# Attention scores from float16 pairs of q and k, in place of float32 products

**Profile.** How to read it: one execution, slowest core, us unless ns; L and a number is a source line. 1 busy time by engine, 2 the same in 40 slices (tenths; PEclk the granted TensorE clock), 3 DMA queues, 4 the chain that set the end, 5 groups by cost and what they waited for, 6 DMA issues and landing times.

```text
span 654.3 us, 27659 instructions
## 1 busy us (share of the span) xinstructions
PE 521.0 (80%) x11284; PEld 371.5 (57%) x11285; DVE 415.1 (63%) x1144; ACT 270.3 (41%) x482; POOL 184.4 (28%) x273
## 2 busy tenths in 40 slices
PE   2489999999999999999999999994741077677760
PEld 1245666666666677666776777763641066565650
DVE  5557777777566666667665666546657255566662
ACT  1033343343344444444565665645410044444440
POOL 4511121121112122121111111002487623444450
PEclk9999999999999999999999999998655577787795
DMA  9801111111122222221111111100011111111119
GB/s 284 293 31 39 51 60 36 48 56 38 52 70 81 76 77 72 72 73 59 61 59 60 60 60 60 61 25 1 22 36 44 32 44 45 45 45 48 48 40 256
DMA packets 56168, 44.58 MB, mean 68 GB/s; under 512 B 6704, under 2 KB 53552, under 8 KB 55840
## 3 DMA queue, kind: packets, MB, share of 16 engines
q1 hardware_dynamic: 53536, 34.66, 17.7%
q0 software_dynamic: 2272, 4.67, 2.1%
q10 hardware_dynamic: 288, 4.19, 1.5%
HBM read 14.64 MB, written 16.28 MB: 47 GB/s over the span
## 4 chain that ended last, share of the span: by engine, by line
PE 58%; issue 10%; DVE 9%; POOL 8%; DMA 8%; SPq 4%; ACT 3%; POOLq 0%; DVEq 0%; ACTq 0%
PE psum L842 18%; PE psum L905 8%; POOL slots L395 6%; PE psum L891 6%; PE psum L962 5%; DMA apart<-qkT 5%; PE psum L849 5%; DVE mrow L567 3%; PE psum L970 3%; SPq L303 2%; PE psum L1067 2%; PE psum L954 2%; PE psum L922 2%; PE psum L1052 1%; PE psum L931 1%
## 5 line engine op out<-in xcount | busy, mean ns | idle before, releaser
L567 DVE TENSOR_REDUCE mrow<-psum 128x16 bf16<-128x1024 f32 x96 | 117.4, 1223 | 111.4 <-PE psum L842 110.9
L430 ACT ACTIVATE probT<-psum 128x1024 f32<-128x1024 f32 x96 | 98.3, 1024 | 104.7 <-PE psum L891 104.7
L842 PE MATMUL psum<-apart,qkT 32*64 32x256 f32 x3072 | 135.3, 403 | 6.5 <-DMA apart<-qkT 2.5
L891 PEld LDWEIGHTS psum<-own,mrow 64*64 64x64 bf16 x3072 | 55.9, 107 | 37.3 <-issue 37.3
L364 POOL TENSOR_TENSOR veps<-mom,eps 128x2 f32<-128x2 f32 x48 | 9.7, 203 | 218.2 <-DVE mom L598 218.2
L842 PEld LDWEIGHTS psum<-apart,qkT 32*64 32x64 f32 x3072 | 46.5, 131 | 43.3 <-issue 24.3
L905 PEld LDWEIGHTS psum<-probT,vb 128*18 128x18 f32 x3072 | 45.0, 97 | 38.5 <-issue 36.6
L891 PE MATMUL psum<-own,mrow 64*64 64x64 bf16 x3072 | 66.6, 194 | 0.0
L905 PE MATMUL psum<-probT,vb 128*18 128x64 f32 x3072 | 61.6, 221 | 1.7 <-ACT probT L430 1.7
L1041 PE MATMUL psum<-consts,xs 128*128 128x128 f32 x39 | 13.2, 339 | 52.3 <-DMA xs<-slots 27.7
L377 POOL TENSOR_TENSOR x<-x,rows 128x256 f32<-128x256 f32 (+1 forms) x32 | 24.3, 759 | 101.7 <-DVE xn L637 99.7
(11 more groups left out here) (135 smaller groups left out, 1004.3 us busy)
## 6 DMA issues: line engine op xcount, KB each, us to landing
apart<-qkT SPq DMA_DIRECT2D x192, 64.0 KB, 1.9
slots<-zero SPq DMA_DIRECT2D x48, 193.5 KB, 3.0
w<-in_w ACTq DMA_DIRECT2D x2, 2048.0 KB, 13.3
xs<-slots SPq DMA_DIRECT2D x39, 64.5 KB, 1.8
ctxT<-in_ctx SPq DMA_DIRECT2D x16, 128.0 KB, 2.7
y<-results SPq DMA_DIRECT2D x4, 512.0 KB, 6.1
out_x<-y SPq DMA_DIRECT2D x4, 512.0 KB, 4.9
results<-ys,result_row POOLq DMA_INDIRECT x39
```

The lines of the kernel that those rows point to most:

```text
L430: nc.scalar.activation(probT[:, t, :], kq_ps, ACT.Exp, scale=SCALE).then_inc(a_exp, 1)
L567: nc.vector.tensor_reduce(mrow[:, t, :], qk_ps.rearrange("p (h s) -> p h s", h=HEADS), AX.X, ALU.max).then_inc(d_max, 1)
L842: last = mm(ps[64 * b:64 * b + 64, bank * 512 + later * 256:bank * 512 + later * 256 + 256], qkT[of, par, which, tok(t, b)], apart[of, par ...
L891: last = mm(kq_ps[of, h * SEQ:(h + 1) * SEQ], mrow[of, t, h:h + 1].broadcast_to([64, SEQ]), own[of, :], start=False, stop=True, skip_group ...
```

**Starting point.**

- median of 3 runs: 659.75 us (658.82 to 661.55)
- profiled execution: its own time, its span: 656.2 us, 654.3 us
- busy over the span: PE, VectorE, ScalarE, GpSimd: 521.0, 415.1, 270.3, 184.4 us
- granted TensorE clock, 0 to 440 us; 440 us to the end: 1.00; 0.72
- score products (line 842), busy, instructions: 135.3 us, 3072
- the shift (line 891), busy, instructions: 66.6 us, 3072
- line 842's idle time before it: 6.5 us, of which 2.5 for the transfers to `apart`
- transfers to `apart`: count, KB each, issue to landing: 192, 64.0 KB, 1.9 us
- one step in layer 1 (shift of one unit at 250.16 to that of the next at 258.15): 8.0 us
- one step in layer 0 (score block at 120.44 to the same at 130.25): 9.8 us

**Reference program.**

```python
x = x + attn(layernorm(x))              # rope, alibi, softmax(q k^T / sqrt(8) + alibi) v, projection
x = x + cross_attn(layernorm(x), ctx)   # q from x, k and v from ctx, with biases
x = x + msa(layernorm1(x)); x = x + moe(layernorm2(x))   # top-1 of 8 experts, width 512
```

**Patch.** q and k are scaled by 16 (in the weights, the biases, the ALiBi selector and the exponential's scale) and split into a large float16 part, made by ScalarE, and a small one, the rest, made by VectorE. The four transfers of a unit now carry 128 partitions each and put, for each slot, the four combinations large-large, large-small, small-large and small-small of one head into 32 rows (8 channels x 4), for q and k alike; `apart` needs no zeros any more, so its clearing goes. A block of products, four matmuls of 256 float32 columns with a 32 x 64 stationary operand before (two instructions each), becomes 16 matmuls of 64 float16 columns. In layer 0 rope's sum goes to a float32 buffer first and the split follows, ScalarE's part behind the transposed input, VectorE's behind the normalised output of another unit. In layers 1 and 2 both parts are read from PSUM. The transfer that clears the slots goes ahead of the four. `w1_parts` gets memory of its own. The projections for k now come first.

```diff
-        qkT = sb("qkT", [P, 2, 2, COLS])
-        apart = sb("apart", [P, 2, 2, SLOTS, COLS])
+        qk32 = sb("qk32", [P, 2 * COLS])
+        split = sb("split", [P, 2, 4, COLS], F16)
+        apart = sb("apart", [P, 2, SLOTS, 2, COLS], F16)
...
-        w1_parts = apart[:, :, :, :, :].rearrange("p a i h c -> p (a i h c)").bitcast(F16)
+        w1_parts = whole("w1_parts", [P, 2 * EXPERTS * HID], F16)
...
             def step(N, G, F, C, V, B, O, par):          # SyncE
+                if F is not None and F.least > 1:
+                    sp.wait_ge(p_s, 2 * F.n - 1)
+                if N is not None:
+                    sp.dma_start(cleared[N.n], zero[:, None, :].broadcast_to([P, CLEAR, DIM + 1])).then_inc(zeroed, 16)
                 if F is not None:
                     f = F.n
-                    sp.wait_ge(a_qk if F.layer else d_qk, f + 1 - (UNITS if F.layer else 0))
-                    for s in range(SLOTS):
-                        sp.dma_start(apart[s::SLOTS, par, :, s, :], qkT[s::SLOTS, par, :, :]).then_inc(apart_in[par], 16)
+                    for part, of in enumerate((slice(0, 4, 2), slice(0, 4, 3), slice(1, 3), slice(1, 4, 2))):
+                        if part == 0:
+                            sp.wait_ge(a_qk, f + 1)
+                        elif part == 1:
+                            sp.wait_ge(d_lo, f + 1)
+                        sp.dma_start(apart[part::4, par, :, :, :], split[:, par, of, :]).then_inc(apart_in[par], 16)
...
-            nc.gpsimd.memset(apart[:, :, :, :, :], 0.0).then_inc(setup_pool, 1)
...
+            def large_qk(F, par):                        # ScalarE: first in the step of layers 1 and 2
+                f = F.n
+                if F.layer:
+                    act.wait_ge(p_qk, f + 1)
+                else:
+                    act.wait_ge(d_qk, f + 1)
+                if F.least > 1:
+                    act.wait_ge(p_s, 2 * f - 3)
+                if F.layer == 1:
+                    for i in range(2):
+                        last = nc.scalar.activation(split[:, par, 2 * i, :], m1[:, i * COLS:(i + 1) * COLS],
+                                                    ACT.Identity, bias=cols[:, i:i + 1])
+                else:
+                    last = nc.scalar.activation(split[:, par, 0::2, :], k_and_q(m1 if F.layer else qk32[:, :]), ACT.Copy)
+                last.then_inc(a_qk, 1)
...
                         nc.scalar.activation(by_half, by_tile, ACT.Copy).then_inc(a_xT, 1)
+                if F is not None and F.layer == 0:
+                    large_qk(F, par)
...
+                nc.vector.tensor_scalar(wqkv[:, :, 0:2, :], wqkv[:, :, 0:2, :], QK_SCALE, None, ALU.mult).then_inc(qk_scaled, 1)
...
+            def small_qk(F, par):                        # VectorE
+                dve.wait_ge(a_qk, F.n + 1)
+                if F.layer == 1:
+                    for i in range(2):
+                        last = nc.vector.scalar_tensor_tensor(
+                            out=split[:, par, 2 * i + 1, :], in0=m1[:, i * COLS:(i + 1) * COLS], scalar=cols[:, i:i + 1],
+                            in1=split[:, par, 2 * i, :], op0=ALU.add, op1=ALU.subtract)
+                else:
+                    last = nc.vector.tensor_tensor(split[:, par, 1::2, :], k_and_q(m1 if F.layer else qk32[:, :]),
+                                                   split[:, par, 0::2, :], ALU.subtract)
+                last.then_inc(d_lo, 1)
...
+                if F is not None and F.layer:
+                    small_qk(F, par)
                 if C is not None:
                     maxima(C, 0)
...
                                             rc[:, :, :, None].broadcast_to([P, HEADS, 2, HD]), ALU.mult).then_inc(d_on, 1)
+                if F is not None and F.layer == 0:
+                    small_qk(F, par)
...
             def partial(ps, which, par, t, later, first):   # TensorE
-                for bank in range(2):
-                    g = bank + 2 * later
-                    of = slice(32 * g, 32 * g + 32)
-                    for b in range(2):
-                        last = mm(ps[64 * b:64 * b + 64, bank * 512 + later * 256:bank * 512 + later * 256 + 256],
-                                  qkT[of, par, which, tok(t, b)], apart[of, par, 1 - which, :, tok(t, b)],
-                                  start=first, stop=True, skip_group_check=True)
+                for s in range(SLOTS):
+                    for bank in range(2):
+                        g = bank + 2 * later
+                        of = slice(32 * g, 32 * g + 32)
+                        at = bank * 512 + later * 256 + s * SEQ
+                        for b in range(2):
+                            last = mm(ps[64 * b:64 * b + 64, at:at + SEQ],
+                                      apart[of, par, s, which, tok(t, b)], apart[of, par, s, 1 - which, tok(t, b)],
+                                      start=first and s == 0, stop=True, skip_group_check=True)
```

More of the change, by code:

```diff
@@ L34 @@
 SCALE = HD ** -0.5
+QK_SCALE = 16.0
 EXPERTS, HID = 8, 512
@@ L208, in decoder @@
         d_rope, d_qk, v_ready = sem("d_rope"), sem("d_qk"), sem("v_ready")
+        qk_scaled, d_lo = sem("qk_scaled"), sem("d_lo")
         d_rc, d_on, d_res = sem("d_rc"), sem("d_on"), sem("d_res")
@@ L241, in unit, with k_and_q @@
             return Unit(layer, u, layer * UNITS + u, layer * UNITS + least) if 0 <= layer < LAYERS else None
+        def k_and_q(a):
+            return a.rearrange("p (a c) -> p a c", c=COLS)
         def pipeline(eng, step, drained):
@@ L295, in _ @@
             cleared = slots.rearrange("(n t p) d -> n p t d", p=P, t=CLEAR)
-            sp.wait_ge(setup_pool, 4)
+            sp.wait_ge(setup_pool, 3)
             def step(N, G, F, C, V, B, O, par):
+                if F is not None and F.least > 1:
+                    sp.wait_ge(p_s, 2 * F.n - 1)
+                if N is not None:
+                    sp.dma_start(cleared[N.n], zero[:, None, :].broadcast_to([P, CLEAR, DIM + 1])).then_inc(zeroed, 16)
                 if F is not None:
                     f = F.n
-                    sp.wait_ge(a_qk if F.layer else d_qk, f + 1 - (UNITS if F.layer else 0))
-                    for s in range(SLOTS):
-                        sp.dma_start(apart[s::SLOTS, par, :, s, :], qkT[s::SLOTS, par, :, :]).then_inc(apart_in[par], 16)
+                    for part, of in enumerate((slice(0, 4, 2), slice(0, 4, 3), slice(1, 3), slice(1, 4, 2))):
[4 more added lines that the diff above has]
+                        sp.dma_start(apart[part::4, par, :, :, :], split[:, par, of, :]).then_inc(apart_in[par], 16)
                 if N is not None and N.layer == 1 and N.least > UNITS + 1:
@@ L306, in step @@
                     sp.dma_start(ctxT[:, par, :], cv[N.u]).then_inc(ctx_in[par], 16)
-                if N is not None:
-                    sp.dma_start(cleared[N.n], zero[:, None, :].broadcast_to([P, CLEAR, DIM + 1])).then_inc(zeroed, 16)
             pipeline(sp, step, lambda k: None)
@@ L343, in _ @@
             nc.gpsimd.memset(zero[:, :], 0.0).then_inc(setup_pool, 1)
-            nc.gpsimd.memset(apart[:, :, :, :, :], 0.0).then_inc(setup_pool, 1)
-            pool.wait_ge(setup_pool, 4)
+            pool.wait_ge(setup_pool, 3)
             pool.wait_ge(c_in, 16)
@@ L429, in exponentials @@
                     act.wait_ge(p_pv, 2 * n + t - 1)
-                nc.scalar.activation(probT[:, t, :], kq_ps, ACT.Exp, scale=SCALE).then_inc(a_exp, 1)
+                nc.scalar.activation(probT[:, t, :], kq_ps, ACT.Exp, scale=SCALE / QK_SCALE ** 2).then_inc(a_exp, 1)
             def values_apart(F, O, par):
@@ L443, in values_apart @@
                 last.then_inc(v_ready, 1)
+            def large_qk(F, par):
[13 more added lines that the diff above has]
+                last.then_inc(a_qk, 1)
             def step(N, G, F, C, V, B, O, par):
                 if F is not None and F.layer:
[L447 to L456, removed]
+                    large_qk(F, par)
                 if V is not None:
@@ L541, in _ @@
             nc.vector.tensor_scalar(own[:, :], const("pick")[:, 0:SEQ], -1.0, None, ALU.mult)
-            nc.vector.tensor_copy(pick16[:, :], const("pick")).then_inc(setup, 1)
+            nc.vector.tensor_scalar(pick16[:, :], const("pick"), QK_SCALE ** 2, None, ALU.mult).then_inc(setup, 1)
             def late_setup():
                 dve.wait_ge(w_in, 16 * WEIGHTS)
+                nc.vector.tensor_scalar(wqkv[:, :, 0:2, :], wqkv[:, :, 0:2, :], QK_SCALE, None, ALU.mult).then_inc(qk_scaled, 1)
+                nc.vector.tensor_scalar(cols[:, 0:2], cols[:, 0:2], QK_SCALE, None, ALU.mult)
                 exact = probT[:, 0, :].rearrange("p (h s) -> p h s", h=HEADS)
@@ L601, in step @@
                     dve.wait_ge(d_rope, 3 * f + 3)
[L602 to L605, removed]
+                    if F.least:
+                        dve.wait_ge(d_lo, f)
```

(23 more changed lines are left out.)

**Predicted.** TensorE was taken to set the pace where the change acts. From 660 us, 21 us were taken off for layers 1 and 2 and 5 us for layer 0, giving 634 us, range 614 to 664.

**After the run.** The kernel now needs 2.5% more time.

The changed kernel takes 676.38 us (671.76 to 679.08, 4 runs) against 659.29 us (657.3 to 661.55, 4 runs) before: a ratio of 1.025, 95% interval 1.018 to 1.032. It is slower; whether by more than 2% the interval leaves open. The profiled execution took 674.78 us, with a span of 672.9 us (654.3 before).

The account below looks back on a forecast made before the run.

Parts of the forecast that it names:

- The cost of a block of score products: TensorE, four blocks a step: from 0.61 us to about 0.31, taken as 0.37, saving 0.96 us a step.
- What VectorE's new subtraction would take back: Layers 1 and 2: VectorE, busy about 6.4 of a 7.1 us step, leaves 0.65 us of 0.96 saved.
- Layer 0's late split: Layer 0: later, doubled transfers land near the next step's scores, so 0.3 us of 16 steps is kept, 5 us.
- the gain of one steady step: Layers 1 and 2: every step keeps 0.65 us of the 0.96 us saved on score blocks, 21 us in all.
- The way named to the other side: Score blocks stay at 0.62 us (19 ns an instruction); VectorE and transfers add 0.2 us a step: 669 us; slower 0.16.
- Start and experts: The cleared buffer at the kernel's start and the experts' part: about nothing gained or lost.

**Why the prediction was wrong.**

It forecast 634 us, within 614 to 664, and faster; the kernel took 676.38 us, slower by 2.5%.

The main cause is the supply of instructions. The change doubles the score instructions of a step (276 matmuls and as many weight loads, from 212), and about half of the steps are written out in the program instead of looped. There TensorE ran out of instructions: in the changed kernel it stopped 28 times up to 445 us where no wait ended, 30.1 us in all, only where instruction packets were being fetched, and the eight steps of layer 1 from unit 12 to 20 (written out, and the loop's first pass) took 9.24 us each, while the loop behind them took 6.68. The deciding number is that of the float32 kernel with each score product cut into two instructions: nothing else was changed, and these steps went from 8.29 to 9.44 us, where its loop steps went from 8.00 to 8.29. Moving four of the changed kernel's steps into the loops brought it from 676.38 to 657.84 us (beside them the kernel before took 659.29 and 657.77); the same edit left the kernel before where it was (ratio 1.0003).

Point by point:

- The cost of a block of score products, from 0.61 to about 0.31 us, taken as 0.37, by counting rounds of pieces that work side by side: this held. It measured 0.30 us.
- What VectorE's new subtraction would take back, 0.3 us of each step in layers 1 and 2: too cautious. By the rows it was taken from, the load would be 6.3 of a 7.0 us step, not 6.4 of 7.1, which changes nothing. In the loops the steps shortened by 1.32 and 1.28 us, more than four blocks' 4 x 0.31 = 1.24, with VectorE busy 31.56 of 34 us of layer 1's loop. Its load was near the limit and not over it.
- Layer 0's late split, of which 0.3 us a step should be kept: in the loop the size held, 9.80 to 9.44 us, and TensorE waited 0.9 us a step for the transfers. With half of each transfer left out the step took 9.14 us. With the split moved about 2 us forward it took 9.27 to 9.49 us, as the exponential then came later, so the late split was not alone in setting the step, and that the size came out is in part luck. Over all of layer 0 the term failed: 5 us were to be gained, and 2.5 us were lost between units 0 and 12, with 3.5 us of stops among them.
- The step that failed: the gain of one steady step was given to all 32 steps of layers 1 and 2 (0.65 us each, 21 us), as if TensorE hardly stopped in any of them; the price of the added instructions in written-out steps was put at nothing. From unit 12 to the last one 12.2 us were lost instead of 21 gained. The five looped steps of layer 1 that were measured gained 6.6 us and those of layer 2 6.4, as forecast or better; the written-out stretches lost 7.6 and 10.7 us, and the written-out end 6.9. The difference could not be seen in the step times of the kernel before, whose written-out and looped steps were nearly equal (8.29 and 8.00 us). A hint was there: 56 packets of instructions in its page, and a diff that raises the instructions of a step by 30%.
- The way named to the other side, 669 us by small instructions that go no faster than the shift's, came near the time for another reason: the instructions themselves ran at 0.30 / 32 = 9 ns each where they were at hand, twice as fast as the shift's 19.
- Start and experts "about nothing": 2.6 and 1.3 us were lost there.

Two things are not settled. The written-out end took 63.2 us in the changed kernel and 56.2 us after four steps elsewhere had moved into loops, with the same code; five stops of 7.1 us went with it, but why that code then came in time isn't shown. And the stops behind fetches are inferred from their places, their timing (each ends 2.1 to 3.1 us behind the start of a packet) and the counts; the wait for a packet itself isn't recorded, and that the packets are TensorE's is read from their number, 2.25 and 1.75 for each step moved into a loop, in the ratio of the instructions.

**What to carry to other kernels.**

Count the instructions of an engine's step as well as its work. Where code was written out here, TensorE, once it needed instructions faster than they were fetched, stopped at places without a wait ("issue" in the middle of a run of like instructions). So a change that trades long instructions for many short ones belongs in a loop whose body stays on the engine. Before a gain is multiplied by the number of steps, look at which of them are looped, and at the instruction queue's packets beside them.

**What the runs showed of the hardware.**

- Instruction packets came in written-out code and in a loop's first pass: in layer 1's stretch 22 packets of 16.4 KB (1.16 MB for 71) within 91 us in the changed kernel and 22 within 92 us in the float32 kernel with doubled instructions, one in 4.3 to 4.4 us, against 17 within 81 us, one in 5.1 us, in the kernel before. In 35 us of the changed kernel's loop there was none. The Trainium skill, "Runtime: NRT & Kernel Launch", section "Instruction fetch mechanics", says that the instruction memory is refilled in 16 KiB blocks of 256 instructions; the trace's mean packet agrees with that size. It also says that the cost of crossing into the next block is mostly hidden; here it was so at 212 matmuls a step (no stop) and not at 276 (30.1 us of stops), and the measurement decides.
- Halving the bytes of the other transfers did not shorten the stops (34.8 us against 32.9).
- 32 matmuls of 64 float16 columns, in four 32 x 64 pieces at a time with two more row groups following, took 0.30 us, 9 ns each. The Trainium skill, "TensorE: Matmul & The Clock Gate", section "Back-to-back issue gap", gives about 25 ns as the floor from one small matmul to the next; its section "Part 3: Packing small matmuls — row/col tiling" gives about 4 ns for each further tile of a pack. The 9 ns here, with four pieces in turn, lie between them; they are below the floor for single matmuls, so for these packed ones the measurement decides.
- Behind some stops the granted clock was lower: 0.95 on average over 203 to 266 us in the changed kernel, where the kernel before held 1.00 over 190 to 300 us; four matmuls took 0.91 instead of 0.50 us behind a stop of 1.70 us, at about half speed, the lower of the two levels (1.2 and 2.4 GHz). It did not follow each stop: in the float32 kernel with doubled instructions the clock held 1.00 over 205 to 262 us with five stops of 0.9 to 1.4 us.
